# A two-layer attention block on eight cores: the routed product moved ahead of two key products, two head groups' keys copied within SBUF, and other orders around them

## The chip, the cores and the metric

The kernel runs on the 8 NeuronCores of one Trainium2 chip, each with two of the sixteen batch items. No data passes between the cores. The metric is the device time of the slowest core in microseconds (us). A core has a matrix engine (TensorE, PE in the rows; PEld is its weight load), a vector engine (VectorE, DVE), an activation engine (ScalarE, ACT), a general one (GpSimd, POOL) and a sequencer that issues transfers (SyncE, SP); 16 DMA engines move the data. SBUF is the on-chip memory, PSUM the matrix engine's output memory in 8 banks, DRAM the memory off the core.

## The reference

Two layers work on `x` (16 x 56 x 128), a vector `cond` (16 x 128) and a context `ctx` (16 x 1500 x 128). Cut to what matters:

```python
# layer 0: one-head attention from x to ctx, then three experts mixed by a router
nx = layer_norm(x); q = nx @ Wq; k = ctx @ Wk; v = ctx @ Wv
evidence = softmax(q @ k.T * H**-0.5) @ v
combined = concat([nx, evidence, cond])
probs = softmax(combined @ router_W + router_b)
h = silu(combined @ e_w1[e] + e_b1[e])
routed = sum_e((h @ e_w2[e] + e_b2[e]) * probs[e])
g = sigmoid(silu(combined @ gate_w1 + gate_b1) @ gate_w2 + gate_b2)
x1 = x + g * (routed @ out_w + out_b)
# layer 1: 16 heads of 8, queries from x1, keys and values from ctx, both normalised and scaled by cond
q = ada_ln(x1, cond, Wss_q) @ Wq + bq
k, v = split(ada_ln(ctx, cond, Wss_kv) @ Wkv + bkv)
out = x1 + softmax(q @ k.T / sqrt(8)) @ v @ Wp + bp
```

## The kernel before

One core computes both layers for its two batch items b = 0, 1. The 1500 context rows are cut into three chunks c of 500 for the keys, each of four tiles of 125 rows. The program is one instruction stream for each engine, written out by hand; semaphores order the streams against each other, and within an engine nothing overtakes. What an engine waits for holds up everything written behind it.

The first third of the time is layer 0: loads, transposes, first scores and softmax, evidence, the router (`lw`, its spread `lwB` and transpose `lwT`), the experts' hidden values `hs`, weighted to `hw`. Then `routed` (L624, L627) is copied out by ScalarE (L891), multiplied by `ow` (L631), and VectorE makes `x1T` (L1165, L1167). From `x1T` come the second layer norm (L635, L442, L443, the inverse root on VectorE L988 to L1000, spread back by L448) and the queries (`qraw` L639, `qm`, `qp`). Beside this, and written between these steps, stand the keys of layer 1: `keys(b, c)` (L557) makes 500 keys in a PSUM bank.

Scores of layer 1 are made to nearly fp32 precision from bf16 parts. ScalarE writes the first part of a chunk's keys (`first_part`, L869), VectorE (b = 0) or GpSimd (b = 1) the rest, ScalarE the second part (`second_part`, L879) and GpSimd the third (`third_part`, L389), all into `kpc[b]`, 128 rows of channels. The matmuls need another layout: `kst[b]`, where for each of 8 windows w (two heads each) the 16 channels stand in 96 rows, six slots for each channel: three with part 0, two with part 1, one with part 2. Moving the keys from `kpc` to `kst` is the work of SP's queue: it stores each part to a scratch in DRAM (`k_scr`, L324) and fetches from it slot by slot for a group of windows (L332). For b = 0 the groups are windows 0-1, 2-4 and 5-7, for b = 1 0-3 and 4-7. Two pieces, the last part for windows 0 and 1, go straight within SBUF, issued by ScalarE (L917). SP issues in the order of the program and holds at each wait.

The queries get their own blocks `qblk` (a selection product L650, then masked copies: `qsl[0]` and `qsl[2]` by ScalarE L927, `qsl[1]` and `qsl[3]` by VectorE L1193).

Then comes the main stage. For each of 48 `maxima(n)` (b, window w, chunk c, in this order) PE multiplies `qblk` with 500 columns of `kst` (L679) and VectorE takes the row maxima (L1201). After 6, 12, 24, 36 and 48 of them `set_maxima` (L1209 to L1213) makes the negated maxima, `spread_maxima` (L692) puts them into `qblk` as two more rows, and the 48 units of `scores` (L714, exponential on ScalarE L959) and `values` (L736) can use them. PE's order there is fixed: maxima 0 to 5 with two `value_projection`s (L613) between them, `spread_maxima(0)`, then unit by unit two, then one or two further maxima, four score matmuls, and values of an earlier unit. Maximum 0 waits for `kst` windows 0 and 1, maximum 6 for windows 2-4, maximum 15 for 5-7, and maximum 24, at unit 13, for b = 1's windows 0-3:

```python
if c == 0 and w in [lo for lo, hi in K_WINDOWS[b]]:
    if n == 0:
        keep_warm(2, maxima_bank(n))
    pe.wait_ge(sem(f"k_loaded{b}_{w}"), 16 * len(K_PART) + (0 if b or w else 16))
```

`keep_warm` issues matmuls whose result nobody reads.

## Time and profile before

| | us |
|---|---|
| median of 3 runs (103.92 to 104.66) | 103.94 |
| the profiled execution, device time | 104.22 |
| its span on the slowest core, core 5 | 102.4 |
| spans of the eight cores | 100.3 to 102.4 |
| busy in core 5's span: PE / DVE / ACT / POOL | 91.1 / 66.0 / 61.5 / 20.6 |
| VectorE's 48 maxima reductions (L1201) | 29.5 |

Times of rows count from the first instruction of a core. The device time of the profiled execution is 1.8 us more than the span of its slowest core. A busy PE is not PE at its peak: matmuls are pipelined and waits inside the pipeline count as busy. The page is that of core 5; other cores' rows are named with their core.

### The profile page before, as it was taken

The page shows a single profiled execution, that of the slowest core. Times are in us where ns is not written, and L with a number is a line of the kernel's source. Part 1 is how long each engine was busy: PE and PEld are TensorE (multiplying, and loading weights), DVE is VectorE, ACT ScalarE, POOL GpSimd, SP SyncE. Part 2 cuts the span into 40 slices and gives each one's busy share as a digit, 9 for nine tenths or more (in the row PEclk, how much of TensorE's full clock was granted, in tenths as well). Part 3 has the DMA queues.
Part 4 walks back from the last instruction along what each step waited for, and adds up shares of the span by engine and source line. Part 5 has one row for each costly group of instructions (what it writes and reads, how often), then busy time and mean ns, then how long its engine had stood idle before and what let it go on. Part 6 is the DMA issues. An engine that isn't in the chain of part 4 may idle for free.

```text
span 102.4 us, 2628 instructions; the slowest of 8 cores (100.3 to 102.4 us)
## 1 busy us (share of the span) xinstructions
PE 91.1 (89%) x1010; PEld 63.4 (62%) x1010; DVE 66.0 (64%) x202; ACT 61.5 (60%) x131; POOL 20.6 (20%) x29
## 2 busy tenths in 40 slices
PE   5999989999999997998679599899999999899931
PEld 2467538987987786645439276466656667577520
DVE  1157989893487446654969849908999999305040
ACT  7903335678356597499843439466447774996710
POOL 7400000029009534045980000300000000000000
PEclk9999999999999999999995799999999999999998
DMA  2999999400000216779998995985000000000000
GB/s 56 229 197 279 283 335 314 170 13 0 0 6 0 100 66 238 131 160 243 261 135 293 162 213 138 232 221 128 6 0 0 6 0 0 17 1 0 6 0 11
DMA packets 6095, 11.91 MB, mean 116 GB/s; under 512 B 1237, under 2 KB 3029, under 8 KB 6084
## 3 DMA queue, kind: packets, MB, share of 16 engines
q1 hardware_dynamic: 6020, 11.65, 45.5%
q8 instruction: 8, 0.13, 0.5%
q10 hardware_dynamic: 64, 0.10, 0.3%
q14 instruction: 3, 0.02, 0.1%
HBM read 9.29 MB, written 2.36 MB: 114 GB/s over the span
## 4 chain that ended last, share of the span: by engine, by line
PE 56%; DVE 21%; DMA 7%; ACT 6%; issue 4%; SPq 4%; DVEq 0%; ACTq 0%
DVE mx L1201 11%; PE bank L736 8%; DMA kst<-k_scr 7%; PE bank L714 6%; PE bank L466 5%; PE bank L679 4%; PE bank L557 3%; SPq L332 3%; PE bank L459 3%; PE bank L541 3%; PE bank L492 2%; PE bank L756 2%; PE bank L613 2%; PE bank L591 2%; PE bank L534 2%
## 5 line engine op out<-in xcount | busy, mean ns | idle before, releaser
L1201 DVE TENSOR_REDUCE mx<-bank 112x1 f32<-112x500 f32 x48 | 29.5, 670 | 8.2 <-PE bank L679 8.1
L679 PE MATMUL bank<-kst,qblk 96*128 96x500 bf16 x48 | 16.9, 390 | 1.7 <-DMA kst<-k_scr 1.5
L714 PE MATMUL bank<-qblk,kst 98*128 98x112 bf16 x192 | 17.2, 216 | 0.2
L714 PEld LDWEIGHTS bank<-qblk,kst 98*128 98x128 bf16 x192 | 13.1, 100 | 6.7 <-issue 0.9
L959 ACT ACTIVATE pd<-bank 125x448 f32<-125x448 f32 x20 | 10.5, 543 | 8.4 <-PE bank L714 8.1
L959 ACT ACTIVATE P0T<-bank 125x448 f32<-125x448 f32 x15 | 7.8, 543 | 3.7 <-PE bank L714 3.6
L466 PE MATMUL bank<-warm 128*128 128x512 bf16 x19 | 7.2, 498 | 1.5 <-DVE warm L1033 1.2
L1220 DVE RECIPROCAL rsB<-bank 128x112 f32<-128x112 f32 x4 | 3.4, 852 | 7.7 <-PE bank L747 7.7
L679 PEld LDWEIGHTS bank<-kst,qblk 96*128 96x128 bf16 x48 | 4.4, 104 | 5.7 <-DVE mx L1201 2.9
L736 PE MATMUL bank<-pd,v 125*32 125x112 f32 x160 | 7.6, 265 | 0.0
L389 POOL TENSOR_TENSOR kpc<-ctxT,kpc 128x500 bf16<-128x500 f32 x6 | 6.7, 1133 | 2.9 <-ACT kpc L879 2.9
L382 POOL TENSOR_TENSOR hn<-ctxn,rstd 125x512 f32<-125x512 f32 x3 | 3.0, 1040 | 18.7 <-DVE rstd L1030 18.7
L736 PE MATMUL bank<-P0T,v 125*32 125x112 f32 x120 | 5.7, 267 | 0.1
L959 ACT ACTIVATE pe<-bank 125x448 f32<-125x448 f32 x9 | 4.9, 545 | 1.4 <-PE bank L714 1.2
L869 ACT ACTIVATE kpc<-bank,kc 128x500 bf16<-128x500 f32 x6 | 4.1, 685 | 2.0 <-PE bank L557 2.0
L466 PEld LDWEIGHTS bank<-warm 128*128 128x128 bf16 x19 | 2.2, 127 | 4.8 <-issue 3.3
L736 PEld LDWEIGHTS bank<-pd,v 125*32 125x32 f32 x160 | 4.5, 109 | 1.0
L1005 DVE BATCH_NORM_STATS2 st<-ctxn 125x6 f32<-125x128 f32 x24 | 5.1, 277 | 0.0
L796 ACT ACTIVATE ctxT<-bank 128x500 f32<-128x500 f32 x4 | 2.2, 585 | 4.3 <-PE bank L459 4.3
L396 POOL TENSOR_TENSOR ctxT<-ctxT,kpc 128x500 f32<-128x500 f32 x3 | 3.4, 1135 | 6.2 <-ACT ctxT L874 6.2
L613 PE MATMUL bank<-wsc,P 128*125 128x128 f32 x24 | 4.2, 328 | 0.0
L796 ACT ACTIVATE qblk<-bank 2x448 bf16<-2x448 f32 (+1 forms) x5 | 2.3, 462 | 3.0 <-PE bank L692 3.0
(205 smaller groups left out, 180.1 us busy)
## 6 DMA issues: line engine op xcount, KB each, us to landing
kst<-k_scr SPq DMA_DIRECT2D x12, 187.5 KB, 4.7
kst<-k_scr SPq DMA_DIRECT2D x12, 140.6 KB, 4.4
k_scr<-kpc SPq DMA_DIRECT2D x6, 250.0 KB, 5.1
ctxn<-ctx SPq DMA_DIRECT2D x6, 224.0 KB, 5.7
k_scr<-kpc SPq DMA_DIRECT2D x6, 125.0 KB, 5.0
pd<-D SPq DMA_DIRECT2D x1, 513.5 KB, 11.4
pe<-E SPq DMA_DIRECT2D x1, 512.0 KB, 12.0
kst<-k_scr SPq DMA_DIRECT2D x5, 93.8 KB, 3.7
```

The source lines that it names most:

```text
L389: g.tensor_tensor(kpc[b][:, 2, at], kr[b][:, at], kpc[b][:, 1, at], ALU.subtract).then_inc(sem(f"kpart{b}_2"), 1)
L396: g.tensor_tensor(kr[b][:, at], kr[b][:, at], kpc[b][:, 0, at], ALU.subtract).then_inc(sem("k1_rest"), 1)
L466: mm(bank[n][:, 0:512], warm[:, 0:128], warm[:, :], start=True, stop=True)
L613: last = mm(turn_bank(u)[0:KP, j * H:(j + 1) * H], hT[b][:, t * KP:(t + 1) * KP], wsc[:, b, H:2 * H], start=True, stop=True)
L679: mm(bank[maxima_bank(n)][:, 0:CH], qblk[0:SLOTS, b, w, :], kst[b][0:SLOTS, w, c * CH:(c + 1) * CH], start=True, stop=True).then_inc(sem(" ...
L714: last = mm(scB[n % 2][:, j * W2:(j + 1) * W2], kst[b][0:ROWS, w, t * KP:t * KP + FULL], qblk[0:ROWS, b, w, 0:W2], start=True, stop=True)
L736: last = mm(accO[g % 2][at:at + VW, 0:W2], v1[b][:, t, w, :], prob[n % NPROB][:, j * W2:(j + 1) * W2], start=(t == 0), stop=(t == KT - 1), ...
L796: run(dst, src, ACT.Copy, scale=scale).then_inc(turn_free[turn(name)[0]], 1)
L869: run(kpc[b][:, 0, at], turn_bank(u)[:, 0:CH], ACT.Identity, bias=kc[:, b:b + 1]).then_inc(sem(f"kpart{b}_0"), 1)
L959: run(prob[n % NPROB], scB[n % 2][0:KP, 0:HW * W2], ACT.Exp).then_inc(sem("exp_done"), 1)
L1005: chain(v.bn_stats(st[b][:, t, :], ctxn[b][:, t, :]))
L1201: v.tensor_reduce(mx[:, n // NC, n % NC:n % NC + 1], bank[maxima_bank(n)][0:W2, 0:CH], AX.X, ALU.max).then_inc(sem("a_free"), 1)
```

## The change

- **Loads.** Each context chunk is now loaded with all of its 125 rows by two transfers on one semaphore (112 rows and 13 rows), where before the 13 last rows of all three chunks came in one transfer. SP issues 12 context transfers where it issued 8; those for `R`, `own`, `F` and the later weights stand behind them.
- **Routed product.** On PE `keys(0, 1)` and `keys(0, 2)` move behind the routed product and the output product; `centered_weights(1)` moves ahead of the latter, the two `transposes("hT", 1, ...)` behind `qraw`. ScalarE and VectorE follow.
- **Keys within SBUF.** Windows 0 and 1 of b = 0 are groups of their own, and all of their slots are copied from `kpc` to `kst` without DRAM: ten transfers of 16 x 1500 by SP, two by ScalarE as before. b = 1's stores are one for each part, behind all fetches of b = 0.
- **Query blocks.** VectorE makes blocks 0 and 2, ScalarE 1 and 3; maximum 0 waits for VectorE's first alone.
- **Around the maxima.** The two idle matmuls ahead of maximum 0 are gone. `keys(1, 1)` and `keys(1, 2)` stand behind maxima 2 and 3, `value_projection(0, 2)` and `(1, 0)` behind maximum 5.

```diff
-K_WINDOWS = ((0, 2), (2, 5), (5, 8)), ((0, 4), (4, 8))
+K_WINDOWS = ((0, 1), (1, 2), (2, 5), (5, 8)), ((0, 4), (4, 8))
...
-            queue.dma_start(ctxn[b][0:CTX_SPLIT, tiles, :], context(b)[0:CTX_SPLIT, tiles]).then_inc(sem(f"loaded_ctx{b}_{c}"), 16)
+            for rows_of in (slice(0, CTX_SPLIT), slice(CTX_SPLIT, KP)):
+                queue.dma_start(ctxn[b][rows_of, tiles, :], context(b)[rows_of, tiles]).then_inc(sem(f"loaded_ctx{b}_{c}"), 16)
...
             store_part(0, 0)
             store(0, 1, 0, 2)
+
+            def copy(part, w):
+
+                sp.wait_ge(sem(f"kpart0_{part}"), NC)
+                for slot in [n for n in range(len(K_PART)) if K_PART[n] == part]:
+                    sp.dma_start(kst[0][slot:SLOTS:SLOT_STEP, w, 0:S], kpc[0][16 * w:16 * w + 16, part, :]).then_inc(sem(f"k_loaded0_{w}"), 16)
+
+            copy(0, 0)
+            copy(1, 0)
             store(0, 1, 2, 3)
+            copy(1, 1)
+            copy(0, 1)
             store(0, 2, 0, 2)
-            fetch_part(0, first, 0)
             store(0, 2, 2, 3)
-            fetch_part(0, first, 1)
-            for windows in K_WINDOWS[0][1:]:
+            for windows in K_WINDOWS[0][2:]:
                 for part in range(3):
                     fetch_part(0, windows, part)
-                if windows[0] == K_WINDOWS[0][1][0]:
-                    store_part(1, 0)
-            store_part(1, 1)
-            store_part(1, 2)
+            for part in range(3):
+                store(1, part, 0, NC)
...
-                if c == 0 and w % HW == 0:
-                    pe.wait_ge(sem(f"qblk_ready{w // HW}"), 2)
+                if c == 0 and b == 0 and w in (0, HW):
+                    pe.wait_ge(sem("qblk_of_dve"), 1 + w // HW)
+                if c == 0 and b == 0 and w in (1, HW + 1):
+                    pe.wait_ge(sem("qblk_of_act"), 1 + w // HW)
                 if c == 0 and w in [lo for lo, hi in K_WINDOWS[b]]:
-                    if n == 0:
-                        keep_warm(2, maxima_bank(n))
-                    pe.wait_ge(sem(f"k_loaded{b}_{w}"), 16 * len(K_PART) + (0 if b or w else 16))
+                    pe.wait_ge(sem(f"k_loaded{b}_{w}"), 16 * len(K_PART))
...
-            keys(1, 1)
-            keys(1, 2)
             for k in range(FIRST):
                 maxima(k)
-                if k == 2:
-                    value_projection(0, 2)
-                if k == 4:
-                    value_projection(1, 0)
+                if k in (2, 3):
+                    keys(1, k - 1)
+            value_projection(0, 2)
+            value_projection(1, 0)
...
-            rest(0, 2)
-            inverse_sqrt(1)
+            rest(0, 1)
+            inverse_sqrt(1, lambda k: rest(0, 2) if k == 0 else None)
```

SP's queue before, from the first store of keys on (`k_scr<-kpc` is a store, `kst<-k_scr` a fetch; 16x2 are two windows, 16x3 three):

```order
L324 DMA k_scr<-kpc 128x1000
L324 DMA k_scr<-kpc 128x500
L324 DMA k_scr<-kpc 128x1000
L324 DMA k_scr<-kpc 128x500
L324 DMA k_scr<-kpc 128x1000
L332 DMA kst<-k_scr 16x2x1500 x3
L324 DMA k_scr<-kpc 128x500
L332 DMA kst<-k_scr 16x2x1500 x2
L332 DMA kst<-k_scr 16x3x1500 x6
L324 DMA k_scr<-kpc 128x1000
L324 DMA k_scr<-kpc 128x500
L332 DMA kst<-k_scr 16x3x1500 x6
```

The same queue now, to the fetches of b = 1 (`kst<-kpc` is a copy within SBUF of one slot of one window):

```order
L321 DMA k_scr<-kpc 128x1000
L321 DMA k_scr<-kpc 128x500
L321 DMA k_scr<-kpc 128x1000
L347 DMA kst<-kpc 16x1500 x5
L321 DMA k_scr<-kpc 128x500
L347 DMA kst<-kpc 16x1500 x5
L321 DMA k_scr<-kpc 128x1000
L321 DMA k_scr<-kpc 128x500
L329 DMA kst<-k_scr 16x3x1500 x12
L321 DMA k_scr<-kpc 128x1500 x3
L329 DMA kst<-k_scr 16x4x1500 x12
```

Five fetches of two windows have become ten copies of one, and they stand ahead of the first fetch for windows 2-4; the stores of b = 1 went behind all twelve fetches of b = 0.

PE before, from the router's last product (`keys` are the 128x500 rows, `routed` is L624 and L627, the output product L631, the second layer norm starts with `x1T`):

```order
L605 MATMUL bank<-pa,lw 3x112
L557 MATMUL bank<-hT,wsc 128x500
L622 MATMUL bank<-hs,pe 128x112
L624 MATMUL bank<-lwT,rows 128x112
L627 MATMUL bank<-zt,pe 128x112 x6
L557 MATMUL bank<-hT,wsc 128x500
L631 MATMUL bank<-routed,pe 128x112
L550 MATMUL bank<-wraw,pa 128x256
L459 MATMUL bank<-pa,P0T 128x125 x4
L635 MATMUL bank<-x1T,pa 128x112
L459 MATMUL bank<-pa,P0T 128x125 x4
L442 MATMUL bank<-pa 112x1
```

PE now, the same place:

```order
L606 MATMUL bank<-pa,lw 3x112
L622 MATMUL bank<-hs,pe 128x112
L624 MATMUL bank<-lwT,rows 128x112
L627 MATMUL bank<-zt,pe 128x112 x6
L551 MATMUL bank<-wraw,pa 128x256
L631 MATMUL bank<-routed,pe 128x112
L558 MATMUL bank<-hT,wsc 128x500
L634 MATMUL bank<-x1T,pa 128x112
L558 MATMUL bank<-hT,wsc 128x500
L444 MATMUL bank<-pa 112x1
```

The two key products went from ahead of `routed` and ahead of the output product to either side of the first product on `x1T`, and the transposes behind the layer norm.

ScalarE, the difference at the same place (128x500 from `bank,kc` is a first part, from `ctxT` a second part; `hT` transposes are written to `P`):

```order
+L887 ACTIVATE bank<-bank,hgb 128x112
+L879 ACTIVATE kpc<-ctxT 128x500
+L890 ACTIVATE routed<-bank 128x112
+L796 ACTIVATE wsc<-bank 128x256
 L869 ACTIVATE kpc<-bank,kc 128x500
-L888 ACTIVATE bank<-bank,hgb 128x112
-L879 ACTIVATE kpc<-ctxT 128x500
-L891 ACTIVATE routed<-bank 128x112
+L894 ACTIVATE sq<-bank 128x112
+L898 ACTIVATE xs<-bank,scq 128x56 x2
 L869 ACTIVATE kpc<-bank,kc 128x500
 L879 ACTIVATE kpc<-ctxT 128x500
```

The first parts of chunks 1 and 2, and with them all second parts behind them, moved behind `routed` and behind the layer norm's squares.

## Rows read from the trace of the kernel before

**Rows 1.** All cores: span and mean granted TensorE clock.

```profile
core 0: 100.7 us, clock 0.967
```

**Rows 2.** Chain that ended last, core 0: start us, us, what.

```profile
46.20 0.38 PE bank L466
46.58 0.35 PE bank L679
...
66.70 0.32 PE bank L679
```

**Rows 3.** The same chain on core 5.

```profile
35.10 0.85 PE bank L557 x2
...
37.45 0.43 PE bank L459 x4
...
51.80 7.08 DMA kst<-k_scr
...
59.02 0.37 PE bank L679
...
68.69 0.32 PE bank L679
```

**Rows 4.** The same chain on core 4.

```profile
54.51 7.40 DMA k_scr<-kpc
...
61.92 4.52 DMA kst<-k_scr
...
66.58 0.37 PE bank L679
```

**Rows 5.** Core 0, PE in order of time: start, us, operation; maxima 6, 7 and 16, 17.

```profile
51.44 0.60 PE L679 MATMUL bank<-kst,qblk 96*128 96x500 bf16 x2
...
58.65 0.60 PE L679 MATMUL bank<-kst,qblk 96*128 96x500 bf16 x2
```

**Rows 6.** Core 6, the same maxima.

```profile
51.65 0.60 PE L679 MATMUL bank<-kst,qblk 96*128 96x500 bf16 x2
...
57.43 0.59 PE L679 MATMUL bank<-kst,qblk 96*128 96x500 bf16 x2
```

**Rows 7.** Stretch, core 0: us, busy PE PEld DVE ACT POOL (xcount), PEclk, DMA share, GB/s.

```profile
53.00:55.00 2.00, 1.97 (x11) 1.55 (x11) 2.00 (x5) 1.06 (x2) 0.00 (x0) 0.55 0.90 242
```

**Rows 8.** The same stretch of core 6.

```profile
53.00:55.00 2.00, 1.97 (x20) 1.41 (x17) 2.00 (x4) 1.20 (x3) 0.32 (x1) 1.00 0.94 273
```

**Rows 9.** Core 5, SP's issues in order of time: start, us, operation.

```profile
33.77 5.70 SPq L324 DMA_DIRECT2D k_scr<-kpc  x5
...
42.35 4.91 SPq L332 DMA_DIRECT2D kst<-k_scr  x8
47.30 1.04 SPq L324 DMA_DIRECT2D k_scr<-kpc  x2
```

**Rows 10.** Core 5, landing of the six fetches for windows 2-4.

```profile
DMA to landing us min/median/max: 3.6/3.7/4.1
```

**Rows 11.** Core 5, ScalarE in order of time: start, us, operation, idle before.

```profile
33.07 0.68 ACT L869 ACTIVATE kpc<-bank,kc 128x500 bf16<-128x500 f32 x1 [0.66 <-PE bank L557]
...
35.13 0.26 ACT L891 ACTIVATE routed<-bank 128x112 f32<-128x112 f32 x1 [0.64 <-PE bank L627]
...
36.63 0.61 ACT L879 ACTIVATE kpc<-ctxT 128x500 bf16<-128x500 f32 x1
...
39.96 1.25 ACTq L917 DMA_DIRECT2D kst<-kpc  x2
```

**Rows 12.** Core 5, VectorE in order of time.

```profile
36.83 0.73 DVE L1148 SCALAR_TENSOR_TENSOR ctxT<-bank,kc,kpc 128x500 f32<-128x500 f32 x1
38.39 0.16 DVE L988 TENSOR_SCALAR ya<-bank 112x1 int32<-112x1 int32 x1 [0.83 <-PE bank L443]
```

**Rows 13.** DMA view, core 5: issues with KB each and median us to landing.

```profile
pd<-D SPq DMA_DIRECT2D x1, 449.5 KB, 8.1
...
kst<-kpc ACTq DMA_DIRECT2D x2, 46.9 KB, 3.9
```

More of the change, by code:

```diff
@@ L288, in load_context @@
             tiles = slice(TPC * c, TPC * c + TPC)
-            queue.dma_start(ctxn[b][0:CTX_SPLIT, tiles, :], context(b)[0:CTX_SPLIT, tiles]).then_inc(sem(f"loaded_ctx{b}_{c}"), 16)
-        def load_last(queue, b):
-            queue.dma_start(ctxn[b][CTX_SPLIT:KP, :, :], context(b)[CTX_SPLIT:KP]).then_inc(sem(f"loaded_last{b}"), 16)
+            for rows_of in (slice(0, CTX_SPLIT), slice(CTX_SPLIT, KP)):
+                queue.dma_start(ctxn[b][rows_of, tiles, :], context(b)[rows_of, tiles]).then_inc(sem(f"loaded_ctx{b}_{c}"), 16)
         block = ctx.enter_context(nc.Block())
@@ L329, in fetch @@
                 lo, hi = windows
-                sp.wait_ge(sem(f"k_stored{b}_{part}"), 32)
+                sp.wait_ge(sem(f"k_stored{b}_{part}"), 16 if b else 32)
                 for slot in slots:
@@ L615, in value_projection @@
                 fill(u, last)
-            keys(0, 1)
             pe.wait_ge(sem("loaded_E"), 16)
@@ L628, in _ @@
             last.then_inc(sem("routed_full"), 1)
-            keys(0, 2)
+            centered_weights(1)
             pe.wait_ge(sem("routed_ready"), 1)
             mm(bank[3][:, 128:128 + Q], pe_[:, E_AT["ow"]], routed[:, :], start=True, stop=True).then_inc(sem("o2_ready"), 1)
-            centered_weights(1)
-            transposes("hT", 1, 0, hn[1])
+            keys(0, 1)
             pe.wait_ge(sem("x1_ready"), 1)
             mm(bank[2][:, 0:Q], center, x1T[:, :], start=True, stop=True).then_inc(sem("xc_ready"), 1)
-            transposes("hT", 1, 1, hn[1])
+            keys(0, 2)
             layer_norm_var(1)
@@ L639, in _ @@
             mm(bank[7][:, 0:Q], Wq1, xs[:, :], start=True, stop=True).then_inc(sem("qraw_full"), 1)
+            transposes("hT", 1, 0, hn[1])
+            transposes("hT", 1, 1, hn[1])
             value_projection(0, 0)
@@ L710, in scores @@
                 elif n == 0:
-                    pe.wait_ge(sem("qblk_ready1"), 2)
+                    for by in ("act", "dve"):
+                        pe.wait_ge(sem(f"qblk_of_{by}"), 2)
                     pe.wait_ge(sem("ones_loaded"), 16 * B)
@@ L900, in _ @@
                 run(xs[:, at], bank[2][:, at], ACT.Copy, scale=scq[:, b:b + 1]).then_inc(sem("xs_ready"), 1)
-            second_part(0, 2)
-            copy_transposes("hT", 1, 0, hT)
+            first_part(0, 2)
+            second_part(0, 1)
             act.wait_ge(sem("qraw_full"), 1)
             run(qraw[:, :], bank[7][:, 0:Q], ACT.Copy, scale=float(DH) ** -0.5).then_inc(sem("qraw_ready"), 1)
+            copy_transposes("hT", 1, 0, hT)
+            second_part(0, 2)
             def copy_values(b, c):
@@ L914, in _ @@
             act.wait_ge(sem("kpart0_2"), NC)
-            for w in range(*K_WINDOWS[0][0]):
+            for w in range(2):
                 slot = K_PART.index(2)
-                act.dma_start(kst[0][slot:SLOTS:SLOT_STEP, w, 0:S], kpc[0][16 * w:16 * w + 16, 2, :]).then_inc(sem("k_loaded0_0"), 16)
+                act.dma_start(kst[0][slot:SLOTS:SLOT_STEP, w, 0:S], kpc[0][16 * w:16 * w + 16, 2, :]).then_inc(sem(f"k_loaded0_{w}"), 16)
+            copy_values(0, 1)
             copy_transposes("hT", 1, 2, hT)
@@ L922, in _ @@
             for half in range(2):
-                n = 2 * half
+                n = 2 * half + 1
                 act.wait_ge(sem("qs_ready"), n + 1)
@@ L928, in _ @@
                                qsl[n][0:SLOTS, 0:2 * Q].rearrange("p (w b t) -> p w b t", w=2, b=B), ACT.Copy, scale=heads[0:SLOTS, h:h + 1])
-                last.then_inc(sem(f"qblk_ready{half}"), 1)
-            copy_values(0, 1)
+                last.then_inc(sem("qblk_of_act"), 1)
             def copy_maxima(k):
@@ L944, in _ @@
             second_part(1, 2)
+            copy_maxima(0)
             copy_values(1, 0)
-            copy_maxima(0)
             def copy_acc(g):
@@ L1159, in _ @@
             v.tensor_scalar(qc[:, :], m[:, B:2 * B], small["bq"], float(DH) ** -0.5, ALU.add, ALU.mult).then_inc(turn_free[turn(u)[0]], 1)
-            rest(0, 1)
             dve.wait_ge(sem("gth_ready"), 1)
@@ L1195, in _ @@
                                            heads[0:SLOTS, h:h + 1], None, ALU.mult)
-                last.then_inc(sem(f"qblk_ready{half}"), 1)
+                last.then_inc(sem("qblk_of_dve"), 1)
             def reduce_scores(n):
@@ L1207, in set_maxima @@
                 dve.wait_ge(sem("a_free"), NC * at.stop)
-                negated = bank[7][0:W2, FULL * HW - windows:FULL * HW] if k == 0 else nm[:, at]
+                negated = bank[4][0:W2, FULL * HW - windows:FULL * HW] if k == 0 else nm[:, at]
                 chain(v.tensor_reduce(negated, mx[:, at, :], AX.X, ALU.max, negate=True))
```

23 lines of the change are left out of this document (8 added, 15 removed).

## Prediction

> **What bounds the kernel now.** I read the chain of work that ended last, core by core, because the time is that of the slowest of eight cores that do the same work. On an ordinary core (core 0) it runs through ScalarE, the idle matmuls, the first maximum at 46.6 and then maxima until PE reaches maximum 24 at 66.7 [rows 2]; core 0 ends at 100.7 [rows 1], 34.0 later. The slowest core, core 5, reaches the same maximum at 68.7 and ends at 102.4, 33.7 later. Behind maximum 24 the cores run alike; the time is decided ahead of it. Core 5 is late because the last fetch for windows 5-7 took 7.1 us to land and PE could not start maximum 15 before 59.0 [rows 3]. On core 4 maximum 24 waits for b = 1's keys: the last store lands 7.4 us after its issue, the fetch behind it takes 4.5, and PE starts 0.1 later, at 66.6 [rows 4]. So three lines meet at maximum 24: the maxima of b = 0, which need one group of windows after the other; b = 1's keys; and single transfers that come late on one core.
>
> The sum starts at maximum 6, the first that needs windows 2-4. From maximum 6 at 51.4 [rows 5] to maximum 24 at 66.7 core 0 takes 15.3, bound by VectorE's reductions and by PE. Core 6 shows what a part of it is: from maximum 6 to 16 it takes 5.8 where core 0 takes 7.2 [rows 5, 6], and between 53 and 55 its granted clock is 1.00 (2.4 GHz) where core 0's is 0.55, mostly the lower level of 1.2 GHz [rows 7, 8].
>
> **The change, step by step, in core 5's times.**
>
> *Routed product.* ScalarE copies `routed` at 35.13 [rows 11]. A key product of 0.85 no longer stands ahead [rows 3], a wait of some 0.1 for `lwT` comes to light: 34.4. Between there and the layer norm's first product both key products stay, the two groups of transposes (0.43 each [rows 3]) go; so the inverse root on VectorE starts 0.86 less 0.1 earlier, at 37.65 for 38.39 [rows 12]. But `rest(0, 2)`, 0.73 [rows 12], which lay in a gap, now stands between two steps of this root, and some 0.55 of it shows. The queries come 0.2 earlier, no more.
>
> *The keys pay for it.* Before, the first part of chunk 1 was written at 33.07 [rows 11]. Now its product follows routed product (34.35), centered weights (0.45) and output product (0.2), and ends at 35.85; the first part starts at 35.95, 2.9 later. The first part of chunk 2 follows the product on `x1T` and its own key product, at 37.2. The second part of chunk 1, before at 36.63 [rows 11], then starts at 37.75 and ends at 38.35: 1.1 later. Chunk 2's second part and GpSimd's thirds are about 1 later too.
>
> *SP's queue.* This decides. Before, the eight fetches that end with windows 2-4 were issued from 42.35 in 4.91, 0.61 each, until 47.26 [rows 9]; windows 2-4 landed 3.7 after the issue [rows 10] (last near 50.8), ahead of maximum 6. Now SP can store part 1 from 38.35 on and then issues without a pause: four stores of 0.52 (the pair of 1.04 [rows 9]), ten copies, six fetches of 0.61. No copy is issued by SP in the rows; ScalarE's two of the very same shape took 1.25 [rows 11], 0.62 each. The bounds are a store's 0.52 and 0.7; I take 0.62. Sum: 38.35 + 2.1 + 6.2 + 3.7 = 50.3. The last fetch begins at 49.7 and lands 3.7 later, at 53.4; the bounds of the landing (3.6 to 4.1) give 53.3 to 53.8. The fetch of the third part also needs that part's store, issued at 46 to 46.5; at the 3.7 of the fetches it is there at 50.2 at the latest, 0.6 more at worst. Maximum 6 then starts at 53.5 (52.5 with copies of 0.52), where core 0 had it at 51.4.
>
> *A rule against the row.* By the rows the price of an issue is 0.6 whatever it carries, and five more issues cost 3.1. The Trainium skill, page "DMA: Bandwidth & Descriptors", section "Issuing engines are not separate DMA queues", says that the time to initiate a transfer is usually small relative to the transfer itself. The rows here disagree: a fetch is issued every 0.61. By the rule the five more issues would cost nothing, and it is rival 1.
>
> *The early windows.* Window 0's last copy is issued at 41.4, and it needs 2.5 to 3.9 (3.9 is ScalarE's pair beside other transfers [rows 13]): the first maximum starts near 44.4, 2.2 before core 0's. Window 1's last copy is issued at 45 and lands near 47.8, so maximum 3 waits; `keys(1, 2)` stands behind it. VectorE is done with the first six maxima near 50.5. All this early time ends in the wait for windows 2-4: it is worth nothing. Even without that wait ScalarE's parts of b = 1, one key product later than before, hold `spread_maxima(0)` until 51.6 and maximum 6 until 51.8.
>
> *Query blocks, idle matmuls.* The blocks come by 44, ahead of window 0: nothing. The idle matmuls (0.38 for the one shown [rows 2]) lay ahead of a wait that is now gone: nothing by themselves. If the clock falls earlier without them, the stretch behind maximum 6 is at the lower level as it already is on core 0; that is the 15.3.
>
> *Loads.* SP issues four more transfers, 4 x 0.52 = 2.1, ahead of the weights. The first of these landed 8.1 after its issue [rows 13], so it stood in line behind bytes, and the bytes are the same: nothing, at worst 0.5.
>
> *b = 1's keys.* The last third part comes near 54.5, its store is issued near 55.3, lands 7.4 to 8 later (62.7 to 63.3), the fetch takes 4.5 [rows 4]: 67.2 to 67.8. It stays behind the other line.
>
> **Sum.** Maximum 6 at 53.4, maximum 24 15.2 later at 68.6, the end 34.0 later at 102.6. The execution shown lasted 1.8 more than its slowest span (104.22 against 102.4): 104.4. The slowest of eight cores is some 0.2 behind an average one even without a late transfer: **104.6**. The execution shown stands 0.3 above the median of 103.94; the forecast is 0.6% above that median. Every core becomes as slow as core 5 was; core 5's own late transfer no longer counts, since windows 5-7, issued until 54, land near 58, ahead of maximum 15 at 59.3.
>
> **Rivals.**
>
> 1. *Windows 2-4 arrive in time*, because copies issue faster than 0.62 or landing is quick with little else on the engines. Speaks for it: the engines carry less in that stretch than before. Against: 0.62 is measured on the same shape. Then maximum 6 is at 51.8 (ScalarE's line) and maximum 24 between 66.2, with core 6's clock (1.4 less) and b = 1's keys at the best, and 67.1; the end 100.2 to 101.1; the time 102.2 to 103.1, with the slowest core 102.4 to 103.3.
>
> 2. *b = 1's stores come later still.* They stand behind twelve fetches where a part stood between them before; three pieces of 375 KB. If the last store lands after 64.1 (more than 8.8 after its issue), the fetch of 4.5 ends after 68.6 and takes over. At 65.2 maximum 24 starts at 69.7, the end is 103.7, the time 105.5 to 105.7: slower. For it: 7.4 was needed for a third as many bytes in a piece. Against: fewer of b = 1's fetches compete by then.
>
> 3. *The copies don't bring the first maximum forward*, since they land as late as the fetches did. It would start near 47; since windows 2-4 decide, the time stays at 104.6 up to 104.9.
>
> **How the numbers follow.** Forecast 0.48, rival 1 0.28, rival 2 0.19, rival 3 0.05. The forecast's own range is 103.5 (maximum 6 at 52.5 with copies of 0.52) to 105.4 (0.6 for the store, a single late transfer). About 1% is what a measurement of this kernel can tell from no change: 102.9 to 105.0. Faster: 0.18, the greater part of rival 1. Slower: 0.34, of which 0.18 from the forecast's upper part, 0.15 from rival 2, 0.01 from rival 3. The same: 0.48. For eight times in ten the range reaches into rival 1 to 102.7 and into rival 2 to 106.0.
>
> **What would show it.** Right: `x1T` about 1.1 earlier; the second part of chunk 1 ending near 38.3; SP issuing without a pause from there to 50; the first maximum at 44 to 45; PE idle ahead of maximum 6 by over 1 us, ended by a fetch of `kst`, and maximum 6 between 52.5 and 54 on all cores; maximum 24 near 68.6. Wrong: copies issued in under 0.5, maximum 6 behind `spread_maxima(0)` without a wait for a transfer, or maximum 24 ended by b = 1's fetch.

## Result and the profile after

| | before | after |
|---|---|---|
| median, us | 103.93 (103.57 to 104.66) | 109.06 (108.49 to 109.60) |
| ratio, 95% interval | | 1.048 [1.040, 1.057]: slower |
| the profiled execution, device time | 104.22 | 109.60 |
| span of its slowest core | 102.4 (core 5) | 107.6 (core 4) |
| mean over the eight cores: maximum 0 / 6 / 15 / 24 | 46.7 / 51.6 / 57.1 / 67.0 | 44.7 / 55.0 / 61.2 / 71.2 |
| mean end | 101.0 | 105.3 |

The forecast was 104.6 with a range of 102.7 to 106.0. All ratios here leave out executions that lie over 1.5% above the fastest of their kernel.

The spans show that the loss is on every core, and that core 4 has 2.3 more than the mean of 105.3 (core: span, mean granted clock):

```profile
core 0: 103.6 us, clock 0.980
...
core 4: 107.6 us, clock 0.938
```

The chain of core 4 that ended last, in order of time (start, us, what), in the stretch where [rows 2] went through ScalarE, idle matmuls and maximum 0:

```profile
38.00 0.52 ACT kpc L879
38.53 0.32 SPq L321
38.90 0.61 SPq L347
...
45.79 0.58 SPq L321
46.42 4.67 DMA k_scr<-kpc
51.11 0.55 SPq L329
...
54.89 7.70 DMA kst<-k_scr
62.73 0.37 PE bank L680
```

It runs as the sum said up to 46.4: the second part of chunk 1 ends at 38.5 (forecast 38.35), SP then issues without a pause, a copy (L347) every 0.62, and the third part's last store at 46.42. That store takes 4.67 to land, and only then goes the last fetch for windows 2-4. The chain's last link here is new: the last fetch for windows 5-7 takes 7.70, and PE starts maximum 15 at 62.73. SP's queue of core 4 as a whole (start, us, operation, count) answers to [rows 9]:

```profile
38.90 3.14 SPq L347 DMA_DIRECT2D kst<-kpc  x5
42.08 0.59 SPq L321 DMA_DIRECT2D k_scr<-kpc  x1
42.71 3.04 SPq L347 DMA_DIRECT2D kst<-kpc  x5
45.79 1.07 SPq L321 DMA_DIRECT2D k_scr<-kpc  x2
46.90 8.58 SPq L329 DMA_DIRECT2D kst<-k_scr  x12
```

Its twelve fetches need 8.58, 1.1 more than twelve times 0.62: the wait for that store. The same store held the sixth fetch on cores 2, 3 and 5 too, by 0.9 to 1.2; on the other four cores it landed in time, and the six fetches were issued without a pause. On PE of core 4 (in brackets the idle time ahead and what ended it) the first maximum is 2.3 earlier than [rows 2] had it, and maximum 6 is 3.2 later than [rows 5]:

```profile
44.33 0.80 PE L680 MATMUL bank<-kst,qblk 96*128 96x500 bf16 x3 [0.44 <-DMA kst<-kpc]
...
47.39 0.37 PE L680 MATMUL bank<-kst,qblk 96*128 96x500 bf16 x1 [1.42 <-DMA kst<-kpc]
...
54.65 0.99 PE L680 MATMUL bank<-kst,qblk 96*128 96x500 bf16 x2 [2.80 <-DMA kst<-k_scr]
...
62.73 0.37 PE L680 MATMUL bank<-kst,qblk 96*128 96x500 bf16 x1 [1.63 <-DMA kst<-k_scr]
```

The wait of 2.8 ahead of maximum 6 is 2.0 to 3.2 on the eight cores; before, PE's longest wait between 42 and 78 was 1.5, ahead of `spread_maxima(0)` (core 0 of the kernel before):

```profile
51.25 0.26 PE L692 MATMUL bank<-identb,nm_parts 112*2 112x112 bf16 x2 [1.53 <-DVE nm_parts L1213]
```

What follows the wait of 2.8 is seen in stretches of core 4 (us, PE's busy time with its count, granted clock, DMA share, GB/s):

```profile
52.00:54.00 2.00, 0.00 (x0) 0.83 0.85 234
54.00:56.00 2.00, 1.35 (x7) 0.50 0.84 224
56.00:58.00 2.00, 2.00 (x11) 0.50 0.88 278
58.00:60.00 2.00, 2.00 (x13) 0.50 1.05 268
60.00:62.00 2.00, 1.10 (x9) 0.96 0.73 140
62.00:64.00 2.00, 1.27 (x11) 0.89 0.11 26
64.00:66.00 2.00, 2.00 (x11) 0.50 0.20 33
```

The clock falls to 1.2 GHz at 53.3, inside the wait, and stays there until 60.2, and behind the second wait, for windows 5-7, again from 63.6 to 67. Before, six cores were at that level for 3.4 us, and cores 4 and 6, with the same wait of 1.5, not at all [rows 7 and 8 show a part of it]; after, it is 3 to 7 us on seven cores and 10 on core 4.

In the DMA view of core 4 (KB each, median us from issue to landing) the copies are quick, and b = 1's larger stores are slow, where [rows 4] had 7.4:

```profile
k_scr<-kpc SPq DMA_DIRECT2D x3, 375.0 KB, 8.8
...
kst<-kpc SPq DMA_DIRECT2D x10, 46.9 KB, 2.1
```

b = 1's windows 0-3, forecast for 67.2 to 67.8, land at 69.7 to 71.8, and on cores 0, 1, 2 and 6 it is they that end the wait for maximum 24. Their six fetches can start only when the first of the three stores has landed, at 61.2 to 64.3, and end 4.7 to 7.0 behind the landing of the last one.

### The profile page after: what moved, and what is told of

It reads as the page before. It is cut to its first block, busy times and chain, and to the rows that moved or that the text cites. A ratio compares the mean times of both kernels' runs of the same rounds, so it can differ in the third digit from the quotient of the medians.

```text
span 107.6 us, 2625 instructions; the slowest of 8 cores (103.6 to 107.6 us)
## 1 busy us (share of the span) xinstructions
PE 93.0 (86%) x1008; PEld 64.4 (60%) x1008; DVE 66.2 (61%) x202; ACT 62.0 (58%) x131; POOL 20.6 (19%) x29
## 4 chain that ended last, share of the span: by engine, by line
PE 52%; DVE 16%; DMA 11%; SPq 10%; ACT 5%; issue 3%; DVEq 0%; ACTq 0%
PE bank L738 8%; DMA kst<-k_scr 7%; PE bank L716 7%; DVE mx L1199 7%; PE bank L680 6%; SPq L347 5%; DMA k_scr<-kpc 4%; PE bank L467 3%; SPq L329 3%; PE bank L542 3%; PE bank L758 2%; PE bank L493 2%; PE bank L558 2%; PE bank L535 2%; PE bank L592 2%
## 5 line engine op out<-in xcount | busy, mean ns | idle before, releaser
L680 PE MATMUL bank<-kst,qblk 96*128 96x500 bf16 x48 | 18.4, 428 | 6.5 <-DMA kst<-k_scr 4.4
L716 PEld LDWEIGHTS bank<-qblk,kst 98*128 98x128 bf16 x192 | 13.7, 103 | 7.9 <-issue 3.0
L716 PE MATMUL bank<-qblk,kst 98*128 98x112 bf16 x192 | 17.7, 220 | 0.2
L467 PE MATMUL bank<-warm 128*128 128x512 bf16 x17 | 6.4, 498 | 1.2 <-DVE warm L1033 1.2
L614 PE MATMUL bank<-wsc,P 128*125 128x128 f32 x24 | 4.8, 361 | 0.1
L909 ACT ACTIVATE v<-bank 125x512 f32<-125x512 f32 x6 | 3.6, 598 | 1.8 <-issue 1.8
L614 PEld LDWEIGHTS bank<-wsc,P 128*125 128x125 f32 x24 | 4.1, 257 | 0.3 <-ACT ctxT L874 0.3
## 6 DMA issues: line engine op xcount, KB each, us to landing
kst<-kpc SPq DMA_DIRECT2D x10, 46.9 KB, 2.1
```

Source lines behind the costliest of these rows:

```text
L467: mm(bank[n][:, 0:512], warm[:, 0:128], warm[:, :], start=True, stop=True)
L614: last = mm(turn_bank(u)[0:KP, j * H:(j + 1) * H], hT[b][:, t * KP:(t + 1) * KP], wsc[:, b, H:2 * H], start=True, stop=True)
L680: mm(bank[maxima_bank(n)][:, 0:CH], qblk[0:SLOTS, b, w, :], kst[b][0:SLOTS, w, c * CH:(c + 1) * CH], start=True, stop=True).then_inc(sem(" ...
L716: last = mm(scB[n % 2][:, j * W2:(j + 1) * W2], kst[b][0:ROWS, w, t * KP:t * KP + FULL], qblk[0:ROWS, b, w, 0:W2], start=True, stop=True)
L909: run(v1[b][:, TPC * c:TPC * c + TPC, :, 0:16], turn_bank(u)[0:KP, 0:TPC * H].rearrange("p (t w x) -> p t w x", t=TPC, w=NW), ACT.Copy).th ...
```

## Experiments

The theory at first was the prediction's own: SP's queue decides, only with a larger price. Its rivals: the order around the maxima and the clock that falls in PE's waits; b = 1's transfers; and, later, each edit that the prediction had put at nothing.

What each edit of the change costs by itself, and what the whole costs with one edit taken back; medians of all executions, ratios to the kernel before on the same chip, and from the profiled execution the mean starts of maxima over the eight cores and the slowest span:

| kernel | median, us | ratio | maxima 0 / 6 / 15 / 24 | slowest span |
|---|---|---|---|---|
| before + copies and SP's order | 108.13 | 1.036 [1.029, 1.043] | 47.0 / 54.1 / 60.4 / 70.4 | 106.0 |
| before + order around the maxima | 106.58 | 1.022 [1.002, 1.042] | 46.8 / 53.8 / 59.2 / 69.4 | 104.3 |
| before + routed product first | 108.03 | 1.037 [1.032, 1.042] | 48.3 / 53.8 / 59.9 / 70.3 | 106.1 |
| before + loads by thirds | 110.07 | 1.051 [1.038, 1.064] | 46.5 / 51.4 / 57.9 / 68.7 | 107.7 |
| before + query blocks | 104.47 | 0.994 [0.989, 1.000] | 47.0 / 51.9 / 57.1 / 66.9 | 101.4 |
| before + loads + blocks | 110.63 | 1.056 [1.045, 1.067] | 46.9 / 51.8 / 57.3 / 67.9 | 108.4 |
| before + routed first + loads + blocks | 112.56 | 1.081 [1.059, 1.102] | 47.4 / 52.7 / 59.4 / 71.4 | 109.6 |
| after, keys through DRAM as before | 109.17 | 1.038 [1.027, 1.048] | 47.6 / 55.4 / 60.5 / 70.2 | 106.3 |
| after | 109.06 | 1.048 [1.040, 1.057] | 44.7 / 55.0 / 61.2 / 71.2 | 107.6 |

The ratios rest on two to six executions of each kernel; they show the direction well and the size roughly, and the one for the order around the maxima reaches down to 1.002. Every edit but the blocks is slower alone, by 2 to 5%, and all together cost no more than the dearest one. So the costs are no terms of one sum.

**Keys through DRAM as before, the rest of the change kept.**

```diff
-K_WINDOWS = ((0, 1), (1, 2), (2, 5), (5, 8)), ((0, 4), (4, 8))
+K_WINDOWS = ((0, 2), (2, 5), (5, 8)), ((0, 4), (4, 8))
...
-            copy(0, 0)
-            copy(1, 0)
...
+            fetch_part(0, first, 0)
```

> The changed kernel with SP's queue, the window groups and the stores of b = 1 as before; all else (routed product first, query blocks, no idle matmuls, loads) stays. Theory 1 (SP's queue is late: ten copies ahead of the fetches, b = 1's stores behind all of them): the fetches for windows 2-4 land near 51.9, maximum 6 starts near 52, maximum 24 near 67.3, time 103.5 to 104.8. Rival (the keys moved behind the routed product cost the time, whatever SP does): maximum 24 stays near 71, time 107 or more.

109.17, where the theory had 103.5 to 104.8: taking back the part of which the prediction said "this decides" brings nothing. Windows 2-4 land at 50.0 to 52.9, so SP's queue is mended, but now PE waits for window 0. Core 7 on PE, then its stretches (columns as above):

```profile
48.48 1.41 PE L674 MATMUL bank<-kst,qblk 96*128 96x500 bf16 x3 [4.59 <-DMA kst<-k_scr]
```

```profile
46.00:48.00 2.00, 0.00 (x0) 0.54 0.83 179
48.00:50.00 2.00, 1.52 (x4) 0.50 0.87 243
```

With no `keys(1, x)` and no idle matmuls ahead of maximum 0, PE idles 4.59, the clock falls to half in that wait, and three maxima take 1.41 where core 4 of the changed kernel has 0.80. Only core 5, with a wait of 2.6 and a clock of 0.997, ends at 100.3.

**Copies alone, on the kernel before.**

```diff
+            copy(0, 0)
+            copy(1, 0)
             store(0, 1, 2, 3)
+            copy(1, 1)
+            copy(0, 1)
```

> The kernel before with SP's queue, the window groups and the stores of b = 1 as in the changed one, and nothing else. Theory 1: SP starts its run of issues 1.1 earlier than in the changed kernel (near 37.3), the wait for the third part's store and b = 1's late stores are there all the same; maximum 6 near 54, maximum 24 near 70, time 107 to 108.5. Rival (moved keys): 104 to 105.

108.13. Maximum 6 is at 54.1 for 51.6; core 3 shows what ends its wait:

```profile
53.67 0.58 PE L685 MATMUL bank<-kst,qblk 96*128 96x500 bf16 x2 [1.90 <-DMA kst<-k_scr]
```

This is the step on SP's queue, confirmed alone, with maximum 6, maximum 24 and the time as expected: windows 2-4 land at 52.4 to 54.9. The run has b = 1's stores behind all fetches too, and all eight cores are at 1.2 GHz for 3.4 us or more behind the wait, so its 3.6% is the price of the three together.

**b = 1's stores split and placed as before.**

```diff
+                if windows[0] == 2:
+                    store_part(1, 0)
...
-            for part in range(3):
-                store(1, part, 0, NC)
+            store_part(1, 1)
+            store_part(1, 2)
```

> The changed kernel with b = 1's stores in two pieces for each part and the first part's between the two groups of fetches, as before. If b = 1's line is what lifts maximum 24 from 69 to 71 (on four of the eight cores of the changed kernel its fetch ended there), maximum 24 falls by 0.5 to 1 on those, time 107.5 to 108.5. If the line of b = 0's windows decides alone: 108.5 to 109.5, or later, since the fetches for windows 5-7 now stand behind a store.

109.5 to 115.1 in four executions, too spread for a ratio; windows 5-7 landed at 59.7 to 63.1. In the profiled execution, which took 112.3, b = 1's first windows landed 0.8 earlier on the mean (69.7 for 70.5) and windows 5-7, now behind a store, 1.4 later (61.6 for 60.2). A gain in time is not shown.

**Idle matmuls in the wait ahead of maximum 6.**

```diff
+                    if n == 6:
+                        keep_warm(12, maxima_bank(n))
                     pe.wait_ge(sem(f"k_loaded{b}_{w}"), 16 * len(K_PART))
```

> The changed kernel with twelve idle matmuls (0.21 each at full clock) in the wait ahead of maximum 6, where PE has nothing to do for some 2.8. If the lower clock behind that wait is the part by which maxima 6 to 24 take 16.1 instead of 15.2: granted clock 1.0 from 54 to 59, maxima 6 to 16 in 5.8 to 6.5 instead of 7.9, time 107.5 to 108.3 (b = 1's fetch, near 71, then ends the wait for maximum 24). If the clock is not the cause: 108.5 to 109.5.

111.0, ratio 1.064 [1.055, 1.072], where 107.5 to 108.3 was expected: no gain, and most likely slower still. The clock behind maximum 6 stays at 1.00 on six cores, and maxima 6 to 16 take 5.7 on cores 1, 2 and 5, the price that [rows 6] gave. But a core that is early there waits for b = 1's keys instead. Core 6 at maximum 24, and its stretches behind it:

```profile
72.60 0.57 PE L682 MATMUL bank<-kst,qblk 96*128 96x500 bf16 x1 [2.18 <-DMA kst<-k_scr]
```

```profile
72.00:74.00 2.00, 1.40 (x17) 0.50 0.96 233
74.00:76.00 2.00, 2.00 (x20) 0.50 0.71 182
...
78.00:80.00 2.00, 2.00 (x30) 0.90 0.00 0
```

The fall has moved to a stretch that is bound by PE: maxima 24 to 36 take 10.2 here, 7.9 at the full clock.

**The third part's stores ahead of window 1's copies.**

```diff
+            store(0, 2, 0, 2)
+            store(0, 2, 2, 3)
             copy(1, 1)
             copy(0, 1)
-            store(0, 2, 0, 2)
-            store(0, 2, 2, 3)
```

> The changed kernel with one move in SP's order: the third part's two stores stand ahead of window 1's five copies. Theory (maximum 6 is late because the sixth fetch of windows 2-4 waits for the third part's store, which landed at 48.3 to 51.8): the stores are issued near 43.3 for 46.4, land near 48, the six fetches run through to 50.6, windows 2-4 land near 54.0 on average for 55.0, and the time falls by about 1 to 108. Rival (the landing of stores and fetches is set by what the transfer engines carry, not by the place in SP's queue): the store lands as late, the time stays at 109.

109.2 to 112.8 where 108 was expected, no ratio from four executions so far apart, but the question was maximum 6. SP's queue of core 3 in the profiled execution, which took 111.8:

```profile
42.32 1.54 SPq L321 DMA_DIRECT2D k_scr<-kpc  x3
43.91 2.98 SPq L347 DMA_DIRECT2D kst<-kpc  x5
46.94 7.47 SPq L329 DMA_DIRECT2D kst<-k_scr  x12
```

The stores land at 46.4 to 48.0, the twelve fetches take 7.47 without a pause, and maximum 6 starts at 54.1 for 55.0. That is the gain expected there, and all of it is lost again: maximum 24 starts at 70.5, ended by b = 1's fetch on core 0 as on the seven others:

```profile
70.30 0.37 PE L680 MATMUL bank<-kst,qblk 96*128 96x500 bf16 x1 [1.32 <-DMA kst<-k_scr]
```

**Both, with a steady clock.** The order of the last run, and idle matmuls in two waits:

```diff
+                    if n in (6, 24):
+                        keep_warm(8, maxima_bank(n))
                     pe.wait_ge(sem(f"k_loaded{b}_{w}"), 16 * len(K_PART))
```

> The changed kernel with the third part's stores ahead of window 1's copies, and eight idle matmuls each ahead of maximum 6 and of maximum 24. Theory 5 (what the changed kernel loses behind maximum 6 is the granted clock that falls in PE's waits, and at the end the transfers of b = 1): granted clock 0.95 or more from 50 to 80 on an undisturbed core, maximum 6 near 54, 24 at the landing of b = 1's keys, 69.5 to 71, the stretch behind it 34: 105.5 to 107, faster than the changed kernel by 2 to 3, still slower than the kernel before. Rival (the clock is not what costs; PE waits as long with it): 109.

107.75, ratio 1.034 [1.028, 1.040], 1.3 less than the changed kernel where 2 to 3 was expected, and all cores alike:

```profile
core 4: 105.5 us, clock 0.977
...
core 7: 104.4 us, clock 0.990
```

The clock gives back the spread between the cores, 2.1 on the slowest. It hardly brings maximum 24 forward: 71.1 for 71.2. b = 1's keys land at 69.0 to 71.7, 70.2 on the mean; on cores 1, 4 and 6 they end the wait, elsewhere the eight idle matmuls (1.9) end up to 1.8 behind them. So 70.2, 1.6 above the forecast's 68.6, is about the floor that b = 1's transfers set in this kernel, whatever the clock does.

**The copies issued by GpSimd.**

```diff
             for c in range(NC):
                 third_part(0, c)
+            copy(0, 0)
+            copy(1, 0)
+            copy(1, 1)
+            copy(0, 1)
```

> The changed kernel with the ten copies of windows 0 and 1 issued by GpSimd, behind its third parts (41.2), for SP. Theory 1 (SP's queue decides windows 2-4): SP's fetches are issued from 42 to 46, windows 2-4 land by 50; if GpSimd issues a copy in 0.6, the first maximum starts at 46.5, maximum 3 at 49.5, maximum 6 near 52, time 104 to 105.5. At 1.2 for an issue, which no row shows, window 1 comes at 55 and the keys of b = 1 wait behind the copies on GpSimd: 110 or more. Rival (the copies' and fetches' landing decides, not the issues): windows 2-4 land at 53 or later whoever issues the copies; 108 to 109.

107.79, ratio 1.036 [1.030, 1.042], between the time of the theory (104 to 105.5) and that of its rival. GpSimd issues the ten in 5.03. SP is free, and windows 2-4 land at 50.2 to 51.7 for 54.0 to 55.5 in the changed kernel: for these windows SP's queue was the limit. The Trainium skill, page "DMA: Bandwidth & Descriptors", section "Issuing engines are not separate DMA queues", says that transfers begun by different engines run interleaved on the same sixteen engines, so that a second issuer saves the issuing alone. The trace agrees: windows 2-4 land 3.9 earlier on the mean, since SP has ten issues less, and the copies themselves gained nothing by their new issuer (core 0):

```profile
kst<-kpc POOLq DMA_DIRECT2D x10, 46.9 KB, 5.2
```

The same copies that landed 2.1 after SP's issue now take 5.2, beside SP's stores and fetches; whether the company or the issuer makes them slow, no run tells. Window 0 is late, and PE with it (core 0):

```profile
48.95 1.41 PE L684 MATMUL bank<-kst,qblk 96*128 96x500 bf16 x3 [4.95 <-DMA kst<-kpc]
```

The wait has moved once more, and the first maxima run at half clock.

**Routed product first, with loads and blocks.** PE's, ScalarE's and VectorE's new order ahead of the maxima, everything from there on as before (the edit against the kernel before):

```diff
-            keys(0, 1)
...
-            keys(0, 2)
+            centered_weights(1)
...
+            keys(0, 1)
```

> The kernel before with the routed product first, the query blocks shared anew and the loads by thirds; keys' transfers, the place of the keys of b = 1 and the idle matmuls as before. Theory 2 (what costs in the run without copies is the order around the maxima): chunk 1's parts come 1.1 later, so the early windows do too; first maximum 47.5, maximum 6 near 52.3, time 104.5 to 105. Rival (moving the two key products behind the routed product is what costs): 108 to 109, as in the run without copies.

112.56, the slowest of all, and above what either side had expected (104.5 to 105, or 108 to 109). Maximum 0 is 0.7 later and maximum 6 1.1 later, about as expected; but PE then waits for windows 5-7 on six cores, as they land at 56.9 to 60.3 (before 55.7 to 58.9). Core 2, which is at 1.2 GHz from 59 to 76:

```profile
59.91 0.58 PE L676 MATMUL bank<-kst,qblk 96*128 96x500 bf16 x1 [3.26 <-DMA kst<-k_scr]
```

The same edit without loads and blocks:

> The kernel before with the routed product ahead of the two key products and nothing else of the change. Theory 4 (1.1 later keys push windows 5-7 against the stores of b = 1: they land at 57 to 60, PE waits ahead of maximum 15, its granted clock falls to half, and that is what the run with routed product, blocks and loads together showed): first maximum near 47.3, windows 5-7 at 57 to 60, time 107 to 112. Rival (the loads by thirds or the new blocks were what made that run slow): 103.5 to 104.8, windows 5-7 at 55.5 to 57.

108.03, in the theory's range, and windows 5-7 come at 57.0 to 60.9. But the path is not all the theory's: the first maximum is 1.6 later where 0.6 was expected, PE waits 1.2 to 2.1 ahead of it on every core, three cores lose their clock there, and only four wait ahead of maximum 15. The slowest cores, at 105.5 to 106.1, are three of those four; the three that lost their clock early end at 103.4 to 104.1.

**The order around the maxima alone.**

```diff
-                    if n == 0:
-                        keep_warm(2, maxima_bank(n))
...
-            keys(1, 1)
-            keys(1, 2)
             for k in range(FIRST):
                 maxima(k)
+                if k in (2, 3):
+                    keys(1, k - 1)
```

> The kernel before with the order around the maxima alone: no idle matmuls ahead of maximum 0, the two key products of b = 1 behind maxima 2 and 3, two value projections behind maximum 5. Theory 2: PE has nothing to do between 44 and 46.6, its granted clock falls to half ahead of the first maxima, maximum 6 starts near 55 for 51.5, maximum 24 near 70; time 107 to 109. Rival (the order costs only the key products between the maxima, 0.85 each less what VectorE's reductions hide): maximum 6 at 52 to 52.5, time 104.5 to 105.

106.58, less than expected. A part of the mechanism is the expected one: PE waits 2.1 to 2.8 ahead of maximum 0, and on six cores the clock falls there. Core 1:

```profile
47.33 1.41 PE L677 MATMUL bank<-kst,qblk 96*128 96x500 bf16 x3 [2.80 <-DMA kst<-k_scr]
```

The other part is on SP's queue again. It holds at the store of b = 1's first part, whose keys come later now, and with it at the fetches for windows 5-7 behind it. Core 1, where [rows 9] had that store at 47.30:

```profile
51.21 1.61 SPq L324 DMA_DIRECT2D k_scr<-kpc  x2
52.87 3.68 SPq L332 DMA_DIRECT2D kst<-k_scr  x6
```

Windows 5-7 land at 59.1 on the mean for 56.4, PE waits 0.8 to 2.1 ahead of maximum 15 on all cores, and b = 1's keys land at 68.5 for 66.1.

**Loads and blocks, each alone and together.**

```diff
-            queue.dma_start(ctxn[b][0:CTX_SPLIT, tiles, :], context(b)[0:CTX_SPLIT, tiles]).then_inc(sem(f"loaded_ctx{b}_{c}"), 16)
+            for rows_of in (slice(0, CTX_SPLIT), slice(CTX_SPLIT, KP)):
+                queue.dma_start(ctxn[b][rows_of, tiles, :], context(b)[rows_of, tiles]).then_inc(sem(f"loaded_ctx{b}_{c}"), 16)
```

> The kernel before with the loads by thirds and the query blocks shared anew, and nothing else. Theory 4, and the forecast (nothing, at worst 0.5): 103.6 to 104.6. Rival (these two make the keys late): first maximum near 47.3 or later, 106 or more.

> The kernel before with the loads by thirds and nothing else. Forecast: nothing, 103.6 to 104.6. Rival (the loads are the part of the run with loads and blocks that cost 5.6%): 108 or more, with one core on which windows 5-7 come late, PE waits over 2.5 ahead of maximum 15 and its granted clock stays at half behind it.

> The kernel before with the query blocks shared anew and nothing else. Forecast: nothing, 103.6 to 104.6. Rival (the blocks are the part that cost 5.6%): 108 or more, with the same picture ahead of maximum 15.

The blocks are innocent (0.994). The loads cost 5.1%, and in a way of their own: the first maximum is no later (46.5 for 46.7), most of their cores end as before, and one or a few far later. Loads alone, where six others end at 100.8 to 103.0 and core 0 at 103.9:

```profile
core 7: 107.7 us, clock 0.910
```

In each of the eleven executions of the two kernels with these loads at least one core ends at 107.0 or later with a clock of 0.926 or less, not always the same; in ten of the blocks alone none ends after 104.3. The kernel before knows such a core too, but not always: 8 of its 29 executions beside these have one that ends at 105.6 to 109.7 with a clock of 0.909 to 0.950. So the loads make common what was there before. Core 7, whose windows 5-7 landed at 57.8, waited 2.3 ahead of maximum 15, and then:

```profile
56.00:58.00 2.00, 0.03 (x1) 0.90 1.16 180
58.00:60.00 2.00, 2.00 (x11) 0.50 1.05 178
...
66.00:68.00 2.00, 2.00 (x32) 0.50 1.01 221
...
72.00:74.00 2.00, 2.00 (x28) 0.50 0.00 0
74.00:76.00 2.00, 2.00 (x31) 0.83 0.00 0
```

A wait of 2.3 is followed by some 17 us at half clock, from 57.6 to 74.7. On core 6 of the same execution a longer wait at the same place costs no clock at all:

```profile
58.23 0.37 PE L674 MATMUL bank<-kst,qblk 96*128 96x500 bf16 x1 [2.61 <-DMA kst<-k_scr]
```

Windows 5-7 land 1.2 later on average than before (57.6 for 56.4). Why loads that are done by 25 us do that, no run tells.

**Loads and blocks, with six idle matmuls ahead of maximum 15.**

```diff
+                if n == 15:
+                    keep_warm(6, maxima_bank(n))
```

> Loads by thirds and blocks shared anew, as in the run that took 110.6, with six idle matmuls ahead of maximum 15. Theory 6 (in that run seven cores end at 99.9 to 102.5, and one is late because its clock falls to half for 16 us behind the wait of 2.75 ahead of maximum 15): the granted clock stays at 1.00 there, spans of 100 to 103 on all cores, 103.5 to 105. Rival (the late transfer itself is what costs, the clock little): 108 or more.

105.27, ratio 1.005 [1.000, 1.011] where it was 1.056. Maximum 15 is no earlier (58.5 on the mean), so it was the clock that cost, not the late transfer. The idle matmuls don't always hold it: three of the ten executions still took over 107, and in the profiled execution core 0 lost its clock and ended at 107.2.

**The changed kernel with the loads as before.**

> The changed kernel with the loads as before. Theory 7 (what the loads cost alone lies ahead of maximum 15, and in the changed kernel the waits ahead of maxima 6 and 24 come first, so the parts don't add): 108 to 109.5, maximum 6 at 54.5 to 55.5 as in the changed kernel. Rival (the loads by thirds are the part that makes the changed kernel slow): 104 to 105.5, as the forecast had it for the rest.

110.0 to 112.9 in three executions, ratio 1.063 [1.048, 1.079] (in the profiled one four cores were held up to 442 us, and it is left aside). That is above both expectations. The loads are not what makes the whole change slow: without them the waits ahead of maximum 6 are 2.0 to 3.2 on the four other cores, as in the whole change.

**A steady clock for the kernel before.** Four idle matmuls ahead of the first spread, then also six ahead of maximum 15 and three ahead of maximum 24, then the same with the new blocks:

```diff
+            pe.wait_ge(sem("a_free"), 3)
+            keep_warm(4, maxima_bank(FIRST))
             spread_maxima(0)
```

> The kernel before with four idle matmuls in the wait of 1.5 ahead of the first spread of maxima (49.7 to 51.2). Theory 3 (the lower clock between 52 and 58 on most cores follows that wait): the granted clock stays at 1.00, maxima 6 to 16 take 5.8 for 7.2, maximum 24 starts at 65.2 to 66.7 where b = 1's keys come last; time 102.5 to 103.3, faster than before by 0.6 to 1.4. Rival (b = 1's keys, landed at 65.1 to 66.8, take over, or the clock falls in the wait for them): 103.9 or more.

> The kernel before with idle matmuls in its three waits: four ahead of the first spread of maxima, six ahead of maximum 15, three ahead of maximum 24. Theory 6 (the clock that falls in PE's waits is what makes one core late): 102 to 103.3, faster than before by 0.6 to 1.8. Rival (maximum 24 waits for the keys of b = 1 in any case, at 66 to 67.5, and the idle matmuls delay maximum 15 where windows 5-7 are in time): 103.9 to 105.

> The kernel before with the query blocks shared anew and idle matmuls in its three waits (four ahead of the first spread of maxima, six ahead of maximum 15, three ahead of maximum 24). Theory 6 (late cores come from the clock that falls in the waits): spans of 100 to 101.5 on all cores and granted clock over 0.98, 103 to 104, at best 1% faster than before. Rival (the keys of b = 1 set maximum 24 whatever the clock): 103.9 to 104.6, the same as before.

0.997 [0.991, 1.002], 0.997 [0.991, 1.002] and 1.001 [0.996, 1.007]: no difference that these runs can tell. In the profiled execution of the first kernel core 5 waited 3.1 ahead of maximum 15, was at 1.2 GHz for 17 us and ended at 108.8: a late core without the new loads. With all three waits filled the clock is steady:

```profile
core 1: 101.7 us, clock 0.982
...
core 7: 101.2 us, clock 0.998
```

but maximum 24 stays at 67.2 (67.0 before). Windows 5-7 land no earlier (56.4 on the mean) and the six idle matmuls stand ahead of maximum 15 on every core, so it starts at 57.0 for 57.1. PE comes to the idle matmuls ahead of maximum 24 at 66.4 to 66.9, and b = 1's keys, landing at 65.0 to 67.2, let it start little earlier than that even without them. No kernel here is faster than the one before by as much as 1%; the blocks alone come nearest.

## Why the prediction was wrong

The profiled execution is 5.0 above the forecast (109.6 for 104.6). Its parts: maximum 6 on the mean 1.6 behind the sum's 53.4, from there to maximum 24 1.1 more (16.3 for 15.2), the rest 0.1 more (34.1 for 34.0), the slowest core 2.3 above the mean where 0.2 was allowed, and 2.0 for 1.8 around the span.

- **Right up to SP's queue.** On core 4, `routed` at 34.28 (34.4), the second part of chunk 1 done at 38.5 (38.35), copies of 0.62, the first maximum at 44.3 (44.4), maximum 3 at 47.4 (47.8), and on every core a wait for a fetch ahead of maximum 6. But maximum 6 is at 54.2 to 55.6, on no core between the forecast's 52.5 and 54. Rival 1 would have needed cheap issues; rows and the run with GpSimd as issuer speak against it. Rival 3 fell as well.
- **"that part's store ... is there at 50.2 at the latest, 0.6 more at worst"** is the first term that was mis-sized. On cores 2 to 5 the store took 4.5 to 4.8, not 3.7, landed at 51.1 to 51.8 and held the sixth fetch by 0.9 to 1.2; on the other four it took 2.1 to 3.1 and held nothing. That is 0.5 of the 1.6 on the mean. Another 0.6 is that SP came to its first fetch at 47.3 on the mean, where the sum had 46.65, and the rest is slower issues and landings. Storing the part 3 earlier moved maximum 6 by 0.9.
- **"the stretch behind maximum 6 is at the lower level as it already is on core 0; that is the 15.3"** failed. I took the clock of one wait of 1.5 as the price of any. Waits of 2.0 to 3.2 were followed by 3.4 to 6.8 us at 1.2 GHz, and core 4, with two waits, was there for 10 and needed 18.9 up to maximum 24. With the clock held (and the store moved) the slowest span was 2.1 less, the mean one 0.3.
- **"windows 5-7 ... land near 58, ahead of maximum 15 at 59.3"**: on core 4 they landed at 62.6. "Core 5's own late transfer no longer counts" was wrong: single late transfers come on any core, and a core that waits for one can lose its clock as well.
- **"b = 1's keys ... 67.2 to 67.8. It stays behind the other line"** failed. The last stores landed at 63.4 to 65.7 (62.7 to 63.3 forecast) and the fetches at 69.7 to 71.8, 2 to 4 later than forecast. The sum took one fetch of 4.5 behind the last store; all six wait for the first store now, and the last is there 6.0 behind the last store on the mean. That is rival 2's line, priced too low: with the other waits mended these keys still landed at 70.2 on the mean.
- **"nothing" for the idle matmuls** is not shown by itself. In the whole change window 0 comes at 44.3, and PE waits only 0.3 to 0.6 for it. Where it comes near 46.6, taking the idle matmuls away together with the new order of the key products left waits of 2.1 to 2.8 and cost 2.2% [0.2, 4.2]. **"Loads: nothing, at worst 0.5"** missed: 5.1% alone, though not what decides the sum of all edits. **Blocks: nothing** held.

The common error is one: the sum added delays on one line. The runs show four lines that meet within a microsecond or two (windows 0-1, 2-4, 5-7, and b = 1's keys), all on transfer engines whose share was 0.7 to 1.2 in every stretch of 2 us from 40 to 58 (core 0, before). Each mended line showed the next, and the longer waits often took the clock as well. Three things stay open: what decides how long the clock stays low, why the new loads make windows 5-7 late 30 us after they are done, and whether the eight cores' transfers slow one another.

## What to carry to other kernels

Where several transfers arrive just in time, price an edit not only by the delay it adds but by the longest idle time it leaves on the matrix engine, and look what the clock does behind each wait of a similar length in the profile. Before trusting that a wait moves by so much, mend it alone and see which wait ends next: here maximum 6 gained 0.9 and the end nothing. "Nothing" for an edit far ahead of the path is a forecast like any other and deserves its own run.
